# Two steps of an FP8 quantisation moved from VectorE to GpSimd, GpSimd rows merged, and the segment loop unrolled

## The edit

The quantisation of 512 tokens has five elementwise steps on 128x512 values: clip, mask of the exponent bits, maximum and multiplication of the exponent, addition, subtraction. Clip (`bound`) and maximum with multiplication (`rounding`) go to GpSimd, behind its `prepare` and behind its first gated product; the other three stay on VectorE, behind slots 30, 36 and 40 in place of 27, 33 and 38. GpSimd's row scalings, one instruction for each half of the lanes, become one instruction for both; the k rows times beta are made from the scaled rows and no longer from `raw`, which leaves out `rbeta`. All 24 iterations are unrolled, so all waits are on constants.

```diff
-QUANT_SLOTS = (26, 27, 30, 33, 38)
+QUANT_SLOTS = (30, 36, 40)
+QUANT_OPS = len(QUANT_SLOTS)
...
-            for s in range(FIRST, LOOP_FROM):
-                peeled(s)
-            with eng.Fori(0, LOOP_PAIRS) as m:
-                body(m * 2 + LOOP_FROM, 1, m + LOOP_FROM // 2, lambda d: True)
-                body(m * 2 + LOOP_FROM + 1, 0, m + LOOP_FROM // 2 + 1, lambda d: True)
-            for s in range(LOOP_FROM + 2 * LOOP_PAIRS, LAST + 1):
+            for s in range(FIRST, LAST + 1):
                 peeled(s)
...
+            def per_token(r):
+
+                return r.rearrange("p s t -> p t s").unsqueeze(3).broadcast_to([P, T, SL, DK])
+
             def scaled(dst, which, r):
 
-                for sl in range(SL):
-                    last = tt(dst[:, :, sl, 0:DK], raw[:, which, sl].rearrange("p d t -> p t d"),
-                              r[:, sl, :].unsqueeze(2).broadcast_to([P, T, DK]), ALU.mult)
-                last.then_inc(rows_ok, 1)
+                tt(dst[:, :, :, 0:DK], raw[:, which].rearrange("p s d t -> p t s d"), per_token(r),
+                   ALU.mult).then_inc(rows_ok, 1)
 
             def prepare(n, par, s):
...
-                tt(rbeta[:], rs_qk[:, 1], beta[:], ALU.mult).then_inc(rows_ok, 1)
                 wait(pool, scan_ok, done(s) * SEG_OPS)
                 wait(pool, u_ok, done(s))
                 scaled(wuv, 1, rs_qk[:, 1])
-                pool.wait_ge(rows_ok, n * 4 + 1)
-                scaled(kbv, 1, rbeta)
-                pool.wait_ge(rows_ok, n * 4 + 3)
+                pool.wait_ge(rows_ok, n * 3 + 1)
+                tt(kbv[:], wuv[:, :, :, 0:DK], per_token(beta[:]), ALU.mult).then_inc(rows_ok, 1)
+                pool.wait_ge(rows_ok, n * 3 + 2)
...
+            def bound(n):
+
+                pool.wait_ge(xs_ok, n + 1)
+                nc.gpsimd.tensor_scalar(xs[:], xs[:], FP8_MAX, -FP8_MAX, ALU.min, ALU.max).then_inc(bound_ok, 1)
+
+            def rounding(n):
+
+                pool.wait_ge(quant_ok, n * QUANT_OPS + 1)
+                nc.gpsimd.tensor_scalar(magic[:], magic[:], FP8_MIN_NORMAL, ROUND_TO_4_BITS, ALU.max,
+                                        ALU.mult).then_inc(bound_ok, 1)
...
                 if has(1):
                     prepare(s + 1, 1 - par, s)
+                if has(-3):
+                    bound(s - 3)
                 if has(1):
                     wait(pool, qs_ok, done(s) * 2)
                     scaled(qn_rows[1 - par], 0, rs_qk[:, 0])
...
                 if has(-2):
                     gated(s - 2, 0)
+                if has(-3):
+                    rounding(s - 3)
                 if has(-2):
                     gated(s - 2, 1)
...
                     if k == 0:
-                        dve.wait_ge(xs_ok, n + 1)
-                        V.tensor_scalar(xs[:], xs[:], FP8_MAX, -FP8_MAX, ALU.min, ALU.max).then_inc(quant_ok, 1)
-                        return
-                    dve.wait_ge(quant_ok, n * 5 + k)
-                    if k == 1:
+                        dve.wait_ge(bound_ok, n * 2 + 1)
                         V.tensor_scalar(magic[:].bitcast(I32), xs[:].bitcast(I32), EXPONENT_BITS, None,
                                         ALU.bitwise_and).then_inc(quant_ok, 1)
-                    elif k == 2:
-                        V.tensor_scalar(magic[:], magic[:], FP8_MIN_NORMAL, ROUND_TO_4_BITS, ALU.max,
-                                        ALU.mult).then_inc(quant_ok, 1)
-                    elif k == 3:
+                    elif k == 1:
+                        dve.wait_ge(bound_ok, n * 2 + 2)
                         V.tensor_tensor(xs[:], xs[:], magic[:], ALU.add).then_inc(quant_ok, 1)
                     else:
+                        dve.wait_ge(quant_ok, n * QUANT_OPS + 2)
                         wait(dve, xqtr_ok, n)
                         V.tensor_tensor(flat(xq), xs[:], magic[:], ALU.subtract).then_inc(quant_ok, 1)
```

More of the change, by code:

```diff
@@ L124, in build @@
         beta = sb("beta", [P, SL, T])
-        rbeta = sb("rbeta", [P, SL, T])
         wu_rows = [sb(f"wu_rows{p}", [P, T, SL, 2 * DK]) for p in range(2)]
@@ L210, in build @@
         w1_ok, xs_ok = sem("w1_ok"), sem("xs_ok")
-        quant_ok = sem("quant_ok")
+        bound_ok, quant_ok = sem("bound_ok"), sem("quant_ok")
         xqtr_ok, xqT_ok, lin_ok, w1b_ok = (sem(n) for n in ("xqtr_ok", "xqT_ok", "lin_ok", "w1b_ok"))
@@ L225, in build @@
         FIRST, LAST = -4, NSEG + 3
-        LOOP_FROM, LOOP_PAIRS = 5, (NSEG - 9) // 2
         def is_first(s):
@@ L270, in body @@
                     done(s + 3), done(s) * 2, done(s) * 16, done(s - 1), (s + 3) * 5, s + 3, (s + 2) * LANE_DMAS,
-                    (s + 3) * OUT_DMAS, done(s + 2) * 4, done(s + 2), done(s - 2), done(s - 3), (s + 3) * NORM_OPS + 1))
+                    (s + 3) * OUT_DMAS, done(s + 2) * 3, done(s + 2), done(s - 2), done(s - 3), (s + 3) * NORM_OPS + 1))
                 if has(-1):
@@ L464, in body @@
                 if has(-3):
-                    pe.wait_ge(quant_ok, (s - 3) * 5 + 5)
+                    pe.wait_ge(quant_ok, (s - 3) * QUANT_OPS + QUANT_OPS)
                     wait(pe, ssT_ok, done(s + 3))
@@ L573, in body @@
                     sc.wait_ge(w1_ok, s - 2)
-                    wait(sc, quant_ok, (s - 3) * 5)
+                    wait(sc, quant_ok, (s - 3) * QUANT_OPS)
                     activation(xs[:], w1[:].rearrange("p j d -> p (j d)"), ACT.Copy,
@@ L707, in read_out @@
                 pool.wait_ge(scan_ok, n * SEG_OPS + (half + 1) * (SEG_OPS // 2))
-                pool.wait_ge(rows_ok, n * 4 + 4)
+                pool.wait_ge(rows_ok, n * 3 + 3)
                 wait(pool, osum_ok, n * 2 + half - 1)
@@ L797, in norm @@
                         wait(dve, xn_ok, done(s + 3))
-                        wait(dve, rows_ok, done(s + 1) * 4)
+                        wait(dve, rows_ok, done(s + 1) * 3)
                         wait(dve, y_ok, done(s - 2))
```

## The program it belongs to

```python
def delta_rule(q, k, v, beta):            # per sequence and head
    def step(Sm, inp):
        qi, ki, vi, bi = inp
        Sk = jnp.einsum('bhkv,bhk->bhv', Sm, ki)
        upd = ki[..., :, None] * (vi - Sk)[..., None, :]
        Sm = Sm + bi[..., None, None] * upd
        return (Sm, jnp.einsum('bhkv,bhk->bhv', Sm, qi))
    ...
x1 = rmsnorm(x, ln1)
q, k = l2norm(silu(x1 @ Wq)), l2norm(silu(x1 @ Wk))
v, beta = silu(x1 @ Wv), sigmoid(x1 @ Wb)
h = x + delta_rule(q, k, v, beta) @ Wo
y = rmsnorm(h, ln2)
h = h + silu(y @ Wg) * (y @ Wu) @ Wd
x = layernorm(x + h)                      # w1 in the kernel
x_q = jnp.clip(x / input_scale, -448.0, 448.0)
x_dq = x_q.astype(jnp.float8_e4m3fn).astype(x.dtype) * input_scale
out = layernorm(x + einsum('bsi,oi->bso', x_dq, weight_fp8 * weight_scale) + bias)
```

## The kernel as it stood

| | |
|---|---|
| median of 3 runs | 740.73 us (736.17 to 740.78) |
| profiled execution | 739.29 us, span 737.2 us |
| VectorE (DVE) busy | 569.5 us, 77% of the span |
| GpSimd (POOL) busy | 435.8 us, 59% |
| ScalarE (ACT) busy | 427.6 us, 58% |
| TensorE (PE) busy | 521.5 us, 71% |
| chain that ended last, by engine | DVE 35%, PE 22%, ACT 16%, issue 12%, POOL 8% |

### Profiler output for the unedited kernel

One profiled execution on the slowest core, in us unless ns is written; L12 is line 12 of the kernel. 1 busy time (PEld: TensorE's weight loads), 2 busy tenths in 40 slices (PEclk: granted clock), 3 DMA queues, 4 the chain that ended last, 5 costly groups with the idle time before them and its releaser, 6 DMA issues.

```text
span 737.2 us, 9855 instructions
## 1 busy us (share of the span) xinstructions
PE 521.5 (71%) x2113; PEld 302.1 (41%) x2113; DVE 569.5 (77%) x1402; ACT 427.6 (58%) x1394; POOL 435.8 (59%) x348
## 2 busy tenths in 40 slices
PE   2504256877888888878787788778786777788542
PEld 1101224453545454535354444436363635364231
DVE  5129997989797989797979999888899798951333
ACT  4524044656676768576766676657575454566452
POOL 0073866768577686859584867675859477341100
PEclk9856598999899999899999999999999989899785
DMA  4553134515152434325160707061616020202001
GB/s 107 110 111 48 48 69 85 105 49 107 48 100 69 86 85 87 83 58 110 44 124 22 146 24 144 11 126 32 124 32 124 31 57 0 59 10 48 14 1 28
DMA packets 205714, 51.02 MB, mean 69 GB/s; under 512 B 163168, under 2 KB 205408, under 8 KB 205664
## 3 DMA queue, kind: packets, MB, share of 16 engines
q1 hardware_dynamic: 205664, 50.50, 32.0%
HBM read 27.93 MB, written 22.54 MB: 68 GB/s over the span
## 4 chain that ended last, share of the span: by engine, by line
DVE 35%; PE 22%; ACT 16%; issue 12%; POOL 8%; SPq 3%; DMA 2%; DVEq 1%; ACTq 0%; POOLq 0%
DVE states L853 7%; DVE ws_prod L837 5%; PE ps_p L346 5%; DVE scan_bank L842 5%; DVE outer_bank L844 5%; PE ps_g L360 4%; ACT zz L495 4%; ACT rr L495 3%; POOL qs_prod L711 3%; PE ps_h L374 2%; POOL wu_rows L697 2%; POOL solve_tmp L694 2%; PE ps_g L355 2%; PE ps_z L405 2%; DVE scan_bank L808 2%
## 5 line engine op out<-in xcount | busy, mean ns | idle before, releaser
L711 POOL TENSOR_TENSOR qs_prod<-states,qn_rows 128x2048 f32<-128x2048 f32 x32 | 145.5, 4560 | 14.9 <-DVE states L853 14.9
L853 DVE TENSOR_TENSOR states<-states,outer_bank 128x128 f32<-128x128 f32 x512 | 145.0, 283 | 10.4
L346 PE MATMUL ps_p<-qs_prod,ident 128*128 128x256 f32 x512 | 121.2, 391 | 43.1 <-POOL qs_prod L711 29.4
L346 PEld LDWEIGHTS ps_p<-qs_prod,ident 128*128 128x128 f32 x512 | 97.3, 195 | 70.3 <-POOL qs_prod L711 28.8
L842 DVE TENSOR_REDUCE scan_bank<-ws_prod 128x64 f32<-128x576 f32 x128 | 97.0, 758 | 3.3
L669 POOL TENSOR_TENSOR rbeta<-rs,beta 128x64 f32<-128x64 f32 x16 | 5.1, 319 | 159.0 <-DVE nmean_rs L805 159.0
L837 DVE TENSOR_TENSOR ws_prod<-scan_bank,states 128x512 f32<-128x512 f32 x128 | 88.2, 689 | 4.6
L844 DVE TENSOR_TENSOR outer_bank<-scan_bank,kb_rows 128x512 f32<-128x512 f32 x128 | 89.1, 696 | 2.8
L355 PE MATMUL ps_g<-yT,wg 128*128 128x512 f32 x128 | 72.5, 650 | 24.6 <-ACT pool_gate L511 21.4
L360 PE MATMUL ps_g<-yT,wu 128*128 128x512 f32 x128 | 74.9, 670 | 17.7 <-DVE act L885 17.7
L703 POOL TENSOR_TENSOR act<-pool_gate,pool_up 128x512 f32<-128x512 f32 x32 | 41.3, 1291 | 47.3 <-ACT pool_up L512 35.6
(11 more groups left out here) (107 smaller groups left out, 1111.4 us busy)
## 6 DMA issues: line engine op xcount, KB each, us to landing
d_qkv<-qkvT SPq DMA_DIRECT2D x48, 256.0 KB, 4.7
raw<-d_qkv SPq DMA_DIRECT2D x32, 384.0 KB, 3.4
xa<-in_L_attn_hidden_states SPq DMA_DIRECT2D x64, 64.0 KB, 2.1
d_o<-o_lane SPq DMA_DIRECT2D x16, 256.0 KB, 2.2
xr<-in_L_attn_hidden_states SPq DMA_DIRECT2D x64, 64.0 KB, 2.0
oT<-d_o SPq DMA_DIRECT2D x16, 256.0 KB, 3.4
out<-yout SPq DMA_DIRECT2D x64, 64.0 KB, 2.9
d_stat<-ssT SPq DMA_DIRECT2D x32, 32.0 KB, 1.9
```

The source lines that it names most:

```text
L346: last = mm(ps_o, ident[:], qs_prod[half][:, k, :], start=(k == 0), stop=(k == DK - 1))
L711: tt(qs_prod[half][:].rearrange("p k (t s v) -> p t s v k", s=SL, v=DK), states[:, t0:t0 + HALF].rearrange("p t (s v k) -> p t s v k", s=S ...
L853: V.tensor_tensor(states[:, t0 + i, :], states[:, (t0 + i - 1) % T, :], outer[:, i, :], ALU.subtract).then_inc(scan_ok, 1)
```

## Forecast, written ahead of the run

The prediction took a ring of engines, closing once per segment with VectorE as its longest piece, to bound the kernel where the change acts. It summed 740.7 - 12 - 5.7 + 2 = 725 us, between 711 and 741.

## Measured

Slower: a run takes 1.2% more time than it did.

The changed kernel took 747.12 us (median of 4 runs, 744.61 to 749.93) against 739.34 us (4 runs): a ratio of 1.0118, 95% interval 1.0082 to 1.0153. It is slower by 1.2%, where 725 us were forecast. Its profiled execution took 744.61 us, with a span of 742.9 us.

The account below looks back on a forecast made before the run.

Parts of the forecast that it names:

- 1.0 us net per segment, 12 us in all: Segments bound by the engine ring, some 12: net gain from taking clip and max-and-multiply off VectorE, after the new wait.
- up to 1.1 us had been allowed: VectorE's addition behind slot 36: new wait for GpSimd's exponent bound, up to 1.1 us, about half with a cheaper form.
- the 1.7 us to be saved: VectorE's chain in a segment: clip (0.90 us) and max-and-multiply (0.82 us) taken off, worth about 1.7 us before the wait.
- 2 us against in the last segments: Last segments, VectorE nearly idle: GpSimd's slower steps lengthen the quantisation, an estimated loss of 2 us.
- up to 1.26 us for each: Moved steps on GpSimd: an instruction over 512 elements takes 1.26 us, which sized VectorE's new wait.
- GpSimd's own path hardly grows: GpSimd per segment: merged rows save roughly what the clip adds; the bound fits into 1.48 us idle.
- The gaps at the loop boundaries: VectorE at segment starts: two gaps of about 2.85 us go without the loop, a gain of 5.7 us.
- The way to a slower kernel: GpSimd's scalar instructions over 2 us each, addition waits, solve later, half a microsecond lost per segment: about 748 us; slower, chance 0.08.

## Looking back

### Why the prediction was wrong

**Main cause.** The quantisation on two engines lengthens the end of the kernel (the last full scan and the three iterations that drain the pipeline) by about 9 us, and it saves nothing in the steady iterations ahead of it. With only the last four of the sixteen quantisations put back on VectorE, and the other twelve left as changed, the kernel took 738.7 us (ratio 0.9996) where the changed one took 747.1 us (1.0118). That is 9.0 us by the ratios, as much as the whole loss of 8.7 us. With the unrolling alone it took 733.7 us (0.9915); with unrolling and merged rows, and the whole quantisation on VectorE, 737.4 us (0.9974). The sum by ratios, of 739 us: unrolling -6.3, merged rows +4.4, the twelve steady quantisations moved +1.6, the last four moved +9.0, together +8.7 us. Each of the two middle terms rests on intervals of about 0.3% on either side, so neither sign is certain. Together they are +6.0 us, and that is clear of the noise: the intervals of 0.9996 (0.9965 to 1.0026) and 0.9915 (0.9884 to 0.9947) do not meet. So the steady iterations gave back about what the unrolling had won. The changed kernel's ratio comes from an earlier series than the other three.

**The step that failed: 1.0 us net per segment, 12 us in all.** The prediction took the clip and the max-and-multiply off VectorE's chain, kept the durations of the three steps that stayed, and took off a wait. The first and the last part held. In eleven steady iterations the two steps and the clip's waits were worth 20.7 us, and the new wait took 9.2 us, 0.84 us per iteration where up to 1.1 us had been allowed. In ten of the eleven iterations there was such a wait, and there time saved on VectorE ahead of it buys nothing. The middle part did not hold: behind their new slots the mask (the step that keeps the exponent's bits) went from 549 to 1195 ns and the subtraction from 1116 to 1632 ns, 12.7 us in all, since GpSimd now runs a product just as they start. So 20.7 us left and 21.9 us came back. The timeline of before already showed the sign: the clip and the max-and-multiply took 0.42 us when GpSimd was idle and about 0.9 and 0.8 us beside it. So about half of the 1.7 us to be saved was time lost to GpSimd, which moving the instruction need not save.

How this bears on the iterations' time stands in this table: eleven steady iterations of one execution each. Starts and ends count from the iteration's first root step (the first step of the inverse roots, once per iteration).

| | VectorE's quantisation, steps and waits, us in eleven | subtraction ends, us | solve starts, us | one iteration, us |
|---|---|---|---|---|
| before | 47.8 | 24.7 | 22.6 | 38.4 |
| unrolling alone | 45.1 | 24.3 | 22.1 | 37.8 |
| unrolling and merged rows | 46.3 | 24.4 | 22.1 | 38.0 |
| changed | 48.8 | 25.6 | 23.4 | 38.5 |
| max-and-multiply back on VectorE | 58.4 | 26.2 | 21.8 | 39.5 |
| GpSimd waits for mask and subtraction | 60.5 | 26.7 | 26.8 | 39.4 |

The 38.4 us of the kernel before include its two gaps, 0.5 us per iteration. In the rows without the loop the iteration grows as VectorE ends the subtraction later, but for the last two, which are alike. A later solve is not needed for it: with the max-and-multiply alone back on VectorE the solve starts earliest and the iterations are the longest; the kernel took 748.3 us, although its end was as short as before (117.1 us). In that run TensorE's granted clock was lower as well (mean over these iterations 0.93 of full speed, against 0.95 in the changed kernel; both times mostly at the higher of its two levels, 2.4 GHz), so the size of the effect is not shown by it alone. With GpSimd made to wait the kernel took 750.5 us.

**The second step that failed: 2 us against in the last segments.** It was 8.9 us (126.6 against 117.7 us from the first root step of iteration 15, the last full scan, to the end). The prediction counted longer steps, and there are such: in the last iteration clip to subtraction took 3.2 us before and 5.6 us after (721.73 to 727.30 us), and the three draining iterations lost 3.2 us in all. With the max-and-multiply alone back on VectorE the whole loss of the end went (117.1 us). The prediction missed the larger part, 5.75 us in the last full scan. There the addition waited 2.56 us for GpSimd, which moved the subtraction from ahead of GpSimd's 4.5 us read-out product to behind its start; it took 4.60 us in place of 0.69 us. With that product made to wait for the subtraction in this one iteration, and nothing else changed, the iteration fell from 41.0 to 36.4 us (35.3 us before).

**GpSimd's instructions, sized from the wrong rows.** The forecast took up to 1.26 us for each from a two-input product, and half for a cheaper form. The clip took 0.615 us and the max-and-multiply 1.918 us; on VectorE each takes 0.42 us when GpSimd is idle. The forecast also held that GpSimd's own path hardly grows: its busy time grew by 32.5 us, 2.0 us a segment. The Trainium skill, page "GPSIMD Engine Reference", section "Engine selection", calls GpSimd's one-input elementwise work roughly line-rate. The clip's 0.615 us is not far from that; the 1.918 us for the same size are over four times VectorE's, and here the measurement decides.

**What held.** The gaps at the loop boundaries: 5.7 us forecast, 6.3 us measured with the unrolling alone. No other part of the change showed a gain. The way to a slower kernel that the prediction named, at 748 us, came near the measured 747.1 us: steady segments that lose about half a microsecond (against the unrolling alone), a solve that starts later (0.7 us later than before), a longer end. Its cause did not come: neither of GpSimd's two steps took over 2 us, the addition's wait was 0.84 us on average, and the longer VectorE steps were not in it. So part of that nearness is luck.

**What stays open.** How the 6.0 us divide between the merged rows, which shorten GpSimd's work by 0.8 us a segment and yet seem to cost up to 4 us, and the twelve steady quantisations moved. The same code for the twelve iterations up to the last full scan took 461.5, 465.3 and 469.1 us in three executions; in eleven of them TensorE was busy for 338.1, 342.0 and 344.6 us, with a mean granted clock of 0.95, 0.94 and 0.94 of full speed. Whether the clock is the cause of that difference is not shown.

### What to carry to other kernels

Before work is moved from VectorE to GpSimd, see how long the same instruction takes when GpSimd is idle: what it takes beyond that may be GpSimd's doing, and can fall on whatever VectorE runs in its place. Where two engines hold each other up, it matters who starts first: here a subtraction that came half a microsecond behind a long product took nearly as long as the whole product (4.60 us in place of 0.69). And a change is to be costed anew where the pipeline empties: there a slower step can count in full, as in the last iteration, where clip to subtraction took 2.4 us longer and the iteration 2.2 us.

### What the runs showed of the hardware

- Two one-input steps of GpSimd over 128x512 float32 values, with different operations, had different prices: 611 to 622 ns for minimum with maximum, 1917 to 1919 ns for maximum with multiplication, 16 times each.
- VectorE's subtraction of two SBUF tiles took 0.69 us alone and 4.60 us behind a GpSimd product of 4.52 us. VectorE's products with one operand in PSUM stayed between 676 and 700 ns in both kernels, 128 times for each of two kinds, whatever GpSimd ran.
